# Two exponentials of a selective scan's decays made as one ScalarE operation

**Profile.** How to read it: one execution, slowest core, us unless ns; L and a number is a source line. 1 busy time by engine, 2 the same in 40 slices (tenths; PEclk the granted TensorE clock), 3 DMA queues, 4 the chain that set the end, 5 groups by cost and what they waited for, 6 DMA issues and landing times. The chain is left out here.

```text
span 8766.0 us, 82225 instructions
## 1 busy us (share of the span) xinstructions
PE 6545.7 (75%) x15536; PEld 2374.3 (27%) x15536; DVE 7177.7 (82%) x14849; ACT 3449.3 (39%) x4919; POOL 5723.8 (65%) x4570
## 2 busy tenths in 40 slices
PE   6667676799766666679976766667997666666799
PEld 1111111255211111125521111112551111111355
DVE  6999999854699999985479999998547999999863
ACT  4444544222444444422244444442234444444222
POOL 6888888320688888832068888882206888888220
PEclk6666666899666666689966666668996666666899
DMA  5666666200566656620056665661005666666100
GB/s 144 160 171 165 164 166 165 71 9 15 138 165 170 165 160 170 165 64 9 17 138 170 168 166 158 171 166 56 9 17 147 171 164 164 168 167 166 46 9 19
DMA packets 363945, 1073.30 MB, mean 122 GB/s; under 512 B 43056, under 2 KB 61880, under 8 KB 361400
## 3 DMA queue, kind: packets, MB, share of 16 engines
q1 hardware_dynamic: 363448, 1068.36, 44.6%
HBM read 992.69 MB, written 75.50 MB: 122 GB/s over the span
## 5 line engine op out<-in xcount | busy, mean ns | idle before, releaser
L478 POOL TENSOR_TENSOR arena<-arena 128x512 f32<-128x512 f32 x2048 | 2571.8, 1268 | 710.1 <-DVE arena L1408 281.2
L487 POOL TENSOR_TENSOR arena<-arena 128x512 f32<-128x512 f32 x2048 | 2716.6, 1356 | 371.1 <-DMA arena<-scr 364.0
L993 ACT ACTIVATE p_six<-arena,a_neg 128x512 f32<-128x512 f32 x1536 | 1032.9, 685 | 2122.0 <-DVE p_six L1380 1275.4
L612 PE MATMUL p_six<-arena,w_spread 32*128 32x512 f32 x1024 | 844.6, 916 | 461.9 <-DVE arena L1327 461.7
L631 PE MATMUL p_y<-arena,gather 128*32 128x512 f32 x4096 | 796.2, 862 | 35.7 <-POOL arena L478 34.9
L1368 DVE TENSOR_TENSOR p_six<-p_six,arena 128x256 f32<-128x256 f32 x2048 | 771.5, 422 | 3.0 <-POOL arena L487 3.0
L1373 DVE TENSOR_TENSOR arena<-p_six,arena 128x256 f32<-128x256 f32 x2048 | 759.7, 411 | 0.0
L523 POOL TENSOR_TENSOR arena<-img 128x320 f32<-128x320 f32 x256 | 194.6, 796 | 814.6 <-DVE st L1523 474.3
L606 PE MATMUL p_misc<-arena,copy_b 32*128 32x512 f32 x512 | 529.8, 1135 | 208.4 <-ACT arena L975 203.1
L523 POOL TENSOR_TENSOR arena<-arena 128x320 f32<-128x320 f32 x128 | 93.2, 760 | 853.1 <-PE p_six L822 688.2
L1352 DVE TENSOR_TENSOR p_six<-p_six,arena 128x512 f32<-128x512 f32 x512 | 356.2, 696 | 318.8 <-ACT p_six L993 249.5
(11 more groups left out here) (173 smaller groups left out, 12686.3 us busy)
## 6 DMA issues: line engine op xcount, KB each, us to landing
arena<-scr SPq DMA_DIRECT2D x1536, 512.0 KB, 4.8
arena<-scr SPq DMA_DIRECT2D x512, 256.0 KB, 5.1
scr<-arena SPq DMA_DIRECT2D x448, 128.0 KB, 3.5
xt<-in_x_pair SPq DMA_DIRECT2D x64, 256.0 KB, 4.9
arena<-in_x SPq DMA_DIRECT2D x4, 4096.0 KB, 12.4
out<-arena SPq DMA_DIRECT2D x32, 512.0 KB, 2.7
wx<-in_block SPq DMA_DIRECT2D x8, 1920.0 KB, 8.6
c_dsc<-in_dsc SPq DMA_DIRECT2D x1, 768.0 KB
```

The costliest lines, as they stand in the source:

```text
L478: nc.gpsimd.tensor_tensor(S[:, gi % 2, q, :], S[:, gi % 2, q, :], crep[:, buf, q, :], ALU.mult).then_inc(w_ready, 1)
L487: nc.gpsimd.tensor_tensor(g[:, gi % 2, q, :], du_s[:, q, :], brep[:, q, :], ALU.mult).then_inc(g_done, 1)
L612: mm(dec[:, q, :], w_spread[QS[q], gi % GPH, :], delta[QS[q], buf, gi // GPH, :], start=True, stop=True).then_inc(delta_mm, 1)
L993: fn(dec[:, q, :], src, ACT.Exp, scale=a_neg[:, gi:gi + 1]).then_inc(exp_done if q else exp0_done, 1)
```

**Old kernel.**

- time before: 8764.39 us median (8757.46 to 8765.97)
- profiled execution: 8767.78 us, span 8766.0 us
- VectorE (DVE) busy: 7177.7 us, 82%
- TensorE (PE) busy: 6545.7 us, 75%
- GpSimd (POOL) busy: 5723.8 us, 65%
- ScalarE (ACT) busy: 3449.3 us, 39%
- L993, the exponentials from `delta_s`, x1536: 1032.9 us, mean 685 ns
- VectorE idle ahead of L1352, put down to ScalarE's L993: 249.5 us
- granted TensorE clock, mean: 0.736

**Computes.**

```python
xz = xf @ W_in; xp, z = xz[..., :DIN], xz[..., DIN:]
xs = jnp.concatenate([xp, xp[:, ::-1]], axis=0)      # forward and backward
x_dbl = xs @ W_x                                     # step sizes, B and C
delta = jax.nn.softplus(dts + b_dt)
A = -jnp.exp(A_logs)
def step(hst, inp):
    d_t, u_t, B_t, C_t = inp
    dA = jnp.exp(d_t[:, :, None] * A)
    hst = dA * hst + (d_t * u_t)[:, :, None] * B_t[:, None, :]
    return hst, jnp.einsum('bdn,bn->bd', hst, C_t)
...
y = y * jax.nn.gelu(z, approximate=False); y = y @ W_out   # then group norm and residual
```

**Modification.** The exponentials of blocks 2 and 3 become one operation of 1024 columns. It waits for the step that uses block 2's old decays (L1387), the later of the two waits that the separate operations had, and counts two on the same semaphore. The exponential of block 3 had stood ahead of the group's slot 2 work in ScalarE's order; the pair stands behind it.

```diff
+            def exps_pair(T, gi, more):
+
+                act.wait_ge(delta_in, T.at(16 * GROUPS, 16 * more + 16))
+                act.wait_ge(chain, T.at(CPER * GROUPS, CPER * (more - 1) + USED[2]))
+                fn(dec[:, 2:4, :], delta_s[:, 1:3, :], ACT.Exp, scale=a_neg[:, gi:gi + 1]).then_inc(exp_done, 2)
+
...
                     misc_use(T, t, gi, 1, image)
-                    if ahead:
-                        exps(T, (gi + 1) % GROUPS, gi + 1, 3)
                     misc_use(T, t, gi, 2, image)
                     if ahead:
-                        exps(T, (gi + 1) % GROUPS, gi + 1, 2)
+                        exps_pair(T, (gi + 1) % GROUPS, gi + 1)
                         exps(T, (gi + 1) % GROUPS, gi + 1, 1)
                     if gi or not T.first:
                         exps(T, gi, gi, 0)
```

**Estimate beforehand.** VectorE was taken to set the scan's pace; 0.43 + 0.43 - 0.2 = 0.66 us a tile, 40 us in 60 tiles, less some 5 us for copies, gave 8799 us, between 8765 and 8822.

**Effect.** New time over old: 1.0075, so slower.

The changed kernel takes 8828.28 us (8827.48 to 8831.0) against 8764.66 us before: 1.0075 times the time, 95% interval 1.0062 to 1.0087. It is slower by 64 us; the profiled executions lie 59.7 us apart (spans of 8766.0 and 8825.7 us).

What follows compares the result with a forecast made beforehand.

Steps and rivals of the forecast that it cites:

- That the order would cost more than the pair brings: Scan: block 3's exponential behind late copies loses 0.43 us in groups 1 and 7 each, the pair saves 0.2 in group 3.
- Group 1, estimated at 0.43 us: Head of group 1's wait: pair and block 1 behind the late copy take 1.7 us in place of 1.28, 0.43 later.
- Group 7, estimated at 0.43 us: Same order as group 1, a copy in slot 2, where VectorE waited 1.31 us: 0.43 us later again.
- Group 3, estimated at 0.2 us saved: Softplus keeps ScalarE late and all three exponentials came together, 1.90 us; pair and block 1 save 0.2 us.
- 5 us for copies that no longer stand behind block 3's exponential: Slot 2 copies freed from waiting behind block 3's exponential: some 5 us taken off the 40 us loss.
- Group 4, counted as nothing because VectorE doesn't wait for ScalarE behind it: Two table loads drop out between group 4's two Gelus; VectorE doesn't wait for ScalarE behind them, so nothing was counted.
- That the sum a tile is passed on in full and nothing else moves: VectorE is the chain, so the 0.66 us a tile reaches the kernel time in full in 60 of 64 tiles.
- The way to the other side: Group 6's earlier copy shrinks group 7's wait by 0.8 us: net 0.5 us a tile, 8733 us; faster over 0.2%: 0.11.

**Why the prediction had the direction and missed the size.**

The forecast was 35 us slower, 8799 us with a range of 8765 to 8822; the change costs 64 us and lies above the range.

**The main cause.** In the scan VectorE goes through 8 groups of steps in each tile of pixels, and ScalarE makes the exponentials of the next group for blocks 3, 2 and 1, with copies out of a PSUM bank in between, at fixed slots. The change moved block 3's exponential behind the slot 2 copy in ScalarE's order. In groups 1 and 7 that copy comes late, held by TensorE's matmul, and ScalarE sat idle ahead of it (9.83 us in a group 1). So work that had been done early now lay on VectorE's path: group 1 grew from 11.88 to 12.32 us and group 7 from 11.63 to 11.92, 0.72 us a tile, 43 us in 60 tiles. The longer tile then moved group 5 against the steady raster on which TensorE's clock rises. In 19 of the 56 tiles compared (the second to the fifteenth of each of four images) the matmuls behind group 5's state sum, which VectorE needs there, now ran at the lower level (the same eight took 1.94 instead of 1.06 us, at a granted clock of 0.50), VectorE waited over 2.2 us for them instead of about 1.1, and groups 4 and 5 together grew by 0.44 us, 27 us in all. Groups 3 and 6 gave 17 us back. With the old order put back in groups 1 and 7 alone, and the pair kept everywhere else, the kernel took 8763.5 us, 0.9989 times the time before (0.998 to 0.9999): the whole loss is gone.

**That the order would cost more than the pair brings: right.** It was read from VectorE's waits at the head of a group. Two exponentials kept separate but both behind the copy took 8864 us, 36 us more than the pair. The pair saves 0.19 us wherever ScalarE is late. ScalarE's starts lie 0.61 to 0.63 us apart behind an exponential of 512 columns and 1.04 us behind one of 1024. The Trainium skill, "VectorE: DVE Perf Modes", section "The TRN2 errata", gives ScalarE 224 cycles and one per column at 1.2 GHz for an operation from SBUF to SBUF, an estimate of 0.61 and 1.04 us. These exponentials read SBUF and write PSUM, and the spacing of their starts in the traces agrees.

**Group 1, estimated at 0.43 us: measured 0.43.** Its wait varies from tile to tile (1.70 us in one, 2.45 in the next of the changed kernel), and a mere delay elsewhere in the tile, with nothing of the change in it, made group 1 0.2 us longer, so the close match of the mean is partly luck.

**Group 7, estimated at 0.43 us: measured 0.28.** Its slot 2 copy came 9.52 us behind the start of the group in place of 9.67 (means of the same 56 tiles), 0.15 us earlier, and that is as much as the group fell short by; no run changed this copy alone. The shortfall makes 9 us, in the direction away from the miss.

**Group 3, estimated at 0.2 us saved: measured 0.18, right.** The group took 10.83 us with the pair and the old order in groups 1 and 7, and 11.01 us with the exponentials separate, so the saving is the pair's.

**5 us for copies that no longer stand behind block 3's exponential: the size was met, the reason isn't borne out.** Some 6 us came back in group 6 (10.47 to 10.36 us). But with the new order in group 6 and the old one in groups 1 and 7 it took 10.49 us, as before. The match is luck as far as the runs show.

**Group 4, counted as nothing because VectorE doesn't wait for ScalarE behind it: right in the sum, wrong in the reason.** Two table loads of 1.28 us dropped out between the Gelus. In the fourth image of the kernel before VectorE did wait there, 1.10 us a tile, behind one of these loads. With that order alone changed, in the kernel before, group 4 got 1.19 us shorter in the fourth image and group 5 1.19 us longer, since the state sum then came later than VectorE, and the kernel took 8769.3 us against 8770.1.

**That the sum a tile is passed on in full and nothing else moves: this step failed.** The sum took each group's change as additive, TensorE's durations as given, and group 5 as nothing. The groups that it had counted came to 26 us (43 less 17) where it had 35; group 5, which it hadn't, added 27. TensorE's durations hang on where the tile falls on the clock's raster. A pure delay of 0.66 us a tile, two VectorE operations that nobody waits for, cost 65 us in the kernel before, where 39 had gone in. On top of the kernel with the old order in groups 1 and 7 it cost 57 us, with 98.9 us of waits for the state sum in place of 84.0. The Trainium skill, "TensorE: Matmul & The Clock Gate", Part 1, says that the activity window behind the clock is free-running and doesn't start anew with the kernel. The steady raster of the rises in the traces (they stray from it by 0.02 us) agrees.

**What was taken for the cause at first, and wasn't.** TensorE's product of C and B runs 3.8 us earlier with the change and leaves TensorE idle for 4.25 us ahead of group 5. With it held back to its old place the changed kernel took 8832.5 us against 8828.3: it isn't the cause.

**The way to the other side, an earlier copy in group 6 that moves the whole row of copies forward by 1.2 us: seen, but too small to turn the sign.** The slot 2 copy of group 6 came 6.92 us behind the start of the group in place of 7.53, 0.61 us earlier, and the copies behind it only 0.25 us earlier. The mean wait behind group 7 didn't shrink, it grew from 1.26 to 1.54 us. With the old order in groups 1 and 7 the first of these copies came earlier still, at 6.70 us, and the others by 0.04 us alone, so it isn't shown what moved the row by 0.25.

**What stays open.** Why the rise falls in time in one tile and late in another was read as a dependence on the tile's place on the raster, not derived: the traces tie each long wait to a late rise, and the two delays show that the length of the tile is enough to bring them, but no run put group 5 at a chosen place. Of the 57.4 us by which the scans grew, 52 are broken down by group. Why the table load stands behind the wait in the fourth image alone isn't known.

**What to carry to other kernels.**

In an in-order queue, work moved behind an instruction that waits late can cost its full length if it had run in idle time, even on an engine that is 39% busy (0.63 us in group 1 for a separate exponential, as much as ScalarE takes from one to the next): look for the idle time that the moved work used to fill, group by group. In a loop whose end hangs on TensorE at a clock that changes level, a small change of the loop's length can be amplified (39 us of delay became 65) or swallowed (1.19 us gained in group 4 were lost again in group 5); ask the windows for the granted clock at the critical matmuls, and test a gain or loss against a pure delay of the same size before giving it to the edit.

**What the runs showed of the hardware.**

- TensorE's clock rose on a steady raster that no kernel's work shifted (spread 0.02 us in each of the eight traces), and identical tiles alternated or cycled by three through fast and slow matmuls: waits of 2.11 and 0.98 us, or of 2.34, 1.17 and 0.98 us.
- TensorE at the upper level ahead of a burst did not protect the burst: with L612 at 1.12 us for two matmuls, the eight matmuls 7.4 us later still took 1.93 us. In between TensorE sat idle for 2.56 us, and the granted clock was 0.50 right ahead of the eight.
- The same ScalarE table load of 1.28 us cost nothing where it ran in idle time (the first three images) and made VectorE wait 1.10 us where it stood behind a wait (the fourth). Dropping two such loads per tile moved that wait to the state sum and left the kernel at 0.9996 times its time (0.9986 to 1.0006).
